# Output bias of a sequence block: GpSimd's additions to the residual replaced by 32-row products into PSUM

### What does this kernel compute?

```python
y = jax.nn.sigmoid(z) * x_s4
attn = y @ W_out + b_out
x = layernorm(x + attn)
h = layernorm(x) * ln_gamma + ln_beta
z = silu(h @ dequant(fc1_q) + fc1_bias) @ dequant(fc2_q) + fc2_bias
x = layernorm(x + (x + 0.5 * z))
```

### What does the change do?

The bias is held as a high and a low fp16 half, and one row of ones (times the scale of the PSUM values) stands at partitions 0, 32, 64 and 96 of an otherwise zero tile. Before the second block of the output projection, eight products of 32 rows by 512 columns add the bias to the four banks, each bank from its own group of 32 rows of TensorE. VectorE makes the halves once, between two weight splits of the first rounds. GpSimd's additions are gone, and `residual` waits for the loaded x.

```diff
+        bias_hl = sb("bias_hl", [P, 2, D], F16)
+        bias_one = sb("bias_one", [P, P], F16)
...
+            def setup_bias():
+                dve.wait_ge(s_pool0, 4)
+                for t in range(TT):
+                    nc.vector.memset(bias_one[32 * t:32 * t + 1, :], GATE_SCALE * W_SCALE).then_inc(s_bias, 1)
+                nc.vector.tensor_copy(bias_hl[:, 0, :], bout).then_inc(s_bias, 1)
+                dve.wait_ge(s_bias, TT + 1)
+                nc.vector.tensor_tensor(bias_hl[:, 1, :], bout, bias_hl[:, 0, :],
+                                        ALU.subtract).then_inc(s_bias, 1)
...
             def residual(c, t):
                 dve.wait_ge(s_o_ps, nth(c, 4, t + 1))
-                dve.wait_ge(s_xb, nth(c, 4, t + 1))
+                dve.wait_ge(s_xres_in, nth(c, 16, 16))
...
                 setup_ct()
+                setup_bias()
                 split_piece(5)
...
-            def x_bias(c, t):
-                pool.wait_ge(s_xres_in, nth(c, 16, 16))
-                nc.gpsimd.tensor_tensor(xr[:, t, :], xr[:, t, :], bout[:, :], ALU.add).then_inc(s_xb, 1)
...
-                    if R.has_m:
-                        for t in X_BIAS.get(s, ()):
-                            x_bias(R.m, t)
...
+            nc.gpsimd.memset(bias_one[:, :], 0.0).then_inc(s_pool0, 1)
...
-                if e < GATE_POOL - 1 + TT:
-                    x_bias(0, e - GATE_POOL + 1)
...
+            def out_bias():
+                for part in range(2):
+                    for t in range(TT):
+                        rows = slice(32 * t, 32 * t + 32)
+                        nc.tensor.matmul(acc_bank[t][:, :], bias_one[rows, :], bias_hl[rows, part, :],
+                                         start=False, stop=False, tile_position=(32 * t, 0))
...
             def out_proj(c, k, t, before):
...
+                if k == 1 and t == 0:
+                    out_bias()
```

More of the change, by code:

```diff
@@ L82 @@
 STEP_X1B = 8
-X_BIAS = {13: (0, 1), 16: (2, 3)}
 STEP_PREP = 14
@@ L180, in seq_block_kernel @@
         dp_sc = par[:, COL_DP:COL_DP + KE]
-        bout = sb("bout", [P, D], F32)
+        bias_hl = sb("bias_hl", [P, 2, D], F16)
+        bias_one = sb("bias_one", [P, P], F16)
         b2_sc = sb("b2_sc", [P, KD], F32)
@@ L241, in seq_block_kernel @@
         s_xres_in = sem("x_loaded")
-        s_xb = sem("x_plus_bias")
+        s_bias = sem("bias_rows_set")
         s_xp_ps = sem("xp_psum")
@@ L298, in seq_block_kernel @@
         ct_raw = f_ring[0:3 * NS, 0:2, :, :].rearrange("p a b c -> p (a b c)").bitcast(F32)
+        bout = f_ring[:, 2, :, :].rearrange("p a b -> p (a b)").bitcast(F32)
         x_first = [xr, zT]
@@ L444, in _ @@
             for dst, src in ((a_sb[:, :, :], a_d), (selu[:, :], selu_d), (selh[:, :, :, :], selh_d),
-                             (ct_raw, ct_d), (ident[:, :], ident_d), (bout[:, :], bout_d)):
+                             (ct_raw, ct_d), (ident[:, :], ident_d), (bout, bout_d)):
                 sp.dma_start(dst, src).then_inc(s_const, 16)
@@ L1160, in _ @@
             nc.gpsimd.memset(ct3[:, :], 0.0).then_inc(s_pool0, 1)
+            nc.gpsimd.memset(bias_one[:, :], 0.0).then_inc(s_pool0, 1)
             pool.wait_ge(s_const, 16 * 7)
-            pool.wait_ge(s_pool0, 3)
+            pool.wait_ge(s_pool0, 4)
             for n in range(N_FLOAT, N_FLOAT + Q_POOL):
@@ L1481, in first_rounds @@
                 pe.wait_ge(s_ct, 2)
+                pe.wait_ge(s_bias, TT + 2)
                 for e in range(3):
```

### Where does the old version spend its time?

One profiled execution on the slowest core, in us unless ns is written; L12 is line 12 of the kernel. 1 busy time (PEld: TensorE's weight loads), 2 busy tenths in 40 slices (PEclk: granted clock), 3 DMA queues, 4 the chain that ended last, 5 costly groups with the idle time before them and its releaser, 6 DMA issues.

```text
span 2151.6 us, 32158 instructions
## 1 busy us (share of the span) xinstructions
PE 2078.7 (97%) x10134; PEld 912.2 (42%) x10134; DVE 1780.0 (83%) x2803; ACT 1611.8 (75%) x3204; POOL 1200.5 (56%) x971
## 2 busy tenths in 40 slices
PE   8899999999999999999999999999999999989977
PEld 3344444444444444444444444444444444434422
DVE  8877887979889788887978889788897978876777
ACT  5677778787787877778787787877778787786565
POOL 0526466473755637467373764637566373765746
PEclk9999999999999999999999999999999999999988
DMA  6400001010000101001010000100001010000000
GB/s 216 155 3 30 11 20 40 1 50 11 30 30 20 40 1 33 28 21 40 1 50 11 30 30 21 34 7 31 30 20 40 1 50 11 21 20 20 21 20 20
DMA packets 15353, 68.15 MB, mean 32 GB/s; under 512 B 1952, under 2 KB 3616, under 8 KB 9936
## 3 DMA queue, kind: packets, MB, share of 16 engines
q1 hardware_dynamic: 15184, 66.10, 8.8%
HBM read 49.32 MB, written 16.78 MB: 31 GB/s over the span
## 4 chain that ended last, share of the span: by engine, by line
PE 76%; DVE 10%; issue 8%; ACT 2%; POOL 2%; DMA 1%; DVEq 0%; SPq 0%; ACTq 0%; POOLq 0%
PE work L1180 9%; PE work L1303 9%; PE work L1181 9%; PE work L1182 9%; PE work L1291 8%; PE work L1292 8%; PE work L1304 8%; PE acc L1180 4%; PE acc L1182 4%; PE acc L1181 4%; DVE ffn_tmp L916 3%; DVE xT_ring L809 2%; DVE zT L936 2%; PE acc L1239 1%; PE work L1252 1%
## 5 line engine op out<-in xcount | busy, mean ns | idle before, releaser
L916 DVE SCALAR_TENSOR_TENSOR ffn_tmp<-work,par,ffn_tmp 128x512 f32<-128x512 f32 x768 | 574.1, 748 | 162.9 <-PE work L1292 130.6
L1114 POOL TENSOR_TENSOR zT<-zT,tmp 128x512 f32<-128x512 f32 x416 | 553.9, 1340 | 124.9 <-ACT tmp L570 121.1
L1107 POOL TENSOR_TENSOR f_ring<-ffn_tmp,f_ring 128x512 f16<-128x512 f32 x256 | 297.2, 1161 | 462.6 <-ACT f_ring L555 462.5
L936 DVE SCALAR_TENSOR_TENSOR zT<-work,par,zT 128x512 f32<-128x512 f32 x544 | 404.0, 746 | 130.1 <-PE work L1304 128.3
L570 ACT ACTIVATE tmp<-work,par 128x512 f32<-128x512 f32 x416 | 284.3, 684 | 256.9 <-PE work L1304 255.6
L1303 PE MATMUL work<-f_ring,q 128*128 128x512 f16 x1024 | 389.8, 381 | 11.1 <-DVE zT L936 1.5
L1291 PE MATMUL work<-nT,q 128*128 128x512 f16 x1024 | 390.2, 381 | 9.4 <-ACT tmp L533 2.5
L1292 PE MATMUL work<-nT,q 128*128 128x512 f16 x1024 | 389.1, 380 | 0.0
L1304 PE MATMUL work<-f_ring,q 128*128 128x512 f16 x1024 | 388.1, 379 | 0.0
L1180 PE MATMUL work<-xT_ring,win 128*128 128x512 f16 x992 | 376.7, 380 | 5.7 <-DVE xT_ring L809 3.5
L1181 PE MATMUL work<-xT_ring,win 128*128 128x512 f16 x992 | 376.1, 379 | 0.0
(11 more groups left out here) (109 smaller groups left out, 2748.0 us busy)
## 6 DMA issues: line engine op xcount, KB each, us to landing
xr<-x_dram SPq DMA_DIRECT2D x16, 1024.0 KB, 4.8
out_dram<-x1b SPq DMA_DIRECT2D x15, 1024.0 KB, 3.8
conv_acc<-xT_dram SPq DMA_DIRECT2D x28, 512.0 KB, 3.8
x1b<-q_dram SPq DMA_DIRECT2D x4, 1024.0 KB, 4.9
ffn_tmp<-q_dram SPq DMA_DIRECT2D x4, 1024.0 KB, 4.9
ffn_tmp<-win_dram SPq DMA_DIRECT2D x2, 1024.0 KB, 9.0
xr<-xT_dram SPq DMA_DIRECT2D x2, 512.0 KB, 5.2
x1b<-win_dram SPq DMA_DIRECT2D x2, 512.0 KB, 6.9
```

Of the source, the lines that this page charges most:

```text
L916: nc.vector.scalar_tensor_tensor(fa[:, s % 2, :], bank(c, "fc1", (s, g))[:, :], col(COL_S1 + KD * s + g), fa[:, s % 2, :], ALU.mult, ALU.a ...
L936: nc.vector.scalar_tensor_tensor(zT[:, m, :], src[:, :], scale, zT[:, m, :], ALU.mult, ALU.add).then_inc(s_zd, 1)
L1107: nc.gpsimd.tensor_tensor(f_ring[:, s % 3, 1, :], fs[:, s % 2, :], f_ring[:, s % 3, 0, :], ALU.subtract).then_inc(s_flo, 1)
L1114: nc.gpsimd.tensor_tensor(zT[:, m, :], zT[:, m, :], tmp[:, m - 2, :], ALU.add).then_inc(s_zp, 1)
```

### How long did it take before?

| | |
|---|---|
| median of 3 runs | 2156.31 us (2154.25 to 2157.25) |
| the profiled execution, its time and its span | 2154.14 us, 2151.6 us |
| TensorE busy (10134 products) | 2078.7 us, 97% |
| VectorE busy | 1780.0 us, 83% |
| ScalarE busy | 1611.8 us, 75% |
| GpSimd busy | 1200.5 us, 56% |
| of that, the 64 bias additions (L1093) | 82.0 us |
| mean granted clock of TensorE, as a share of full speed | 0.992 |

### What happened to the run time?

The kernel needs nearly the same time, 0.26% more.

The changed kernel takes 2160.29 us against 2156.1 us: a ratio of 1.0026, with a 95% interval of 1.0015 to 1.0036. It is slower by 4.2 us (3.2 to 7.8 us by the interval). One of its nine runs took 2426.75 us, at a mean granted clock of 0.844 where the others have 0.99, and is left out of the ratio. The profiled execution has a span of 2157.2 us, 5.6 us more than before.

The account below looks back on a forecast made before the run. The prediction took TensorE to bound the kernel where the change acts; 9 us for products in 16 chunks and 1.5 us for the set-up made about +10.5 us, so 2167 us, with a range of 2160 to 2178 us.

Parts of the forecast that it names:

- The products' price: TensorE, each chunk: eight products in four overlapping row groups cost 0.43 us plus 0.1 to 0.2 us, 0.55 us.
- going in and out: TensorE around the group of eight products: an extra 0.1 to 0.2 us a chunk.
- The set-up: VectorE, first rounds: two operations of 0.7 us or less and four small ones ahead of the chain, 1.5 us.
- The failed step: Whole rounds: removing GpSimd's 82 us of additions frees nothing on the path that sets the end; TensorE waits 0.3 us.
- The other side: First and last rounds: VectorE's operations run shorter, giving back most of 7 us; about 2156 us; within 0.2% given 0.09.

### Why was the prediction right in its direction and high in its sum?

The forecast was 2167 us, 10.5 us slower, in a range of 2160 to 2178 us. Measured are 2160.29 us, 4.2 us slower, 0.3 us inside the low end. That it lies inside is luck: four of the other runs of the changed kernel took 2159.0 to 2159.7 us, and a term of about 6 us was missing from the sum.

**The main cause.** The kernel is slower because TensorE, which is never free for long in a round, got eight more products a chunk at 0.645 us, and because VectorE's set-up of the bias halves delayed the first rounds. It is slower by only 4.2 us because removing GpSimd's additions removed a hole of 0.435 us in TensorE's stream (two starts that lay 0.65 us apart in place of 0.215 us) in each of 13 rounds. With GpSimd's additions put back beside the products, the kernel took 2168.99 us, 13.1 us slower than before; with the second pair of additions merely left out of the old kernel, and no products, it took 2149.85 us, 6.0 us faster than before.

**The products' price: right mechanism, nearly right size.** The forecast read from narrow fp32 products already in the trace that four groups of the array work at once, and took 0.43 us for two slots and 0.1 to 0.2 us for going in and out, 0.55 us in all. Measured are 0.645 us: in place of 1.72 us for eight in a row, 2.7 times as fast, with 0.10 us going in and 0.54 us up to the next full product. The Trainium skill says in TensorEngine Tiling, section Key Properties, that different tiles can load weights and multiply in parallel, and that changing the tiling mode drains TensorE; the trace agrees with the first by the 2.7 times, and the 0.10 us ahead of the group and the 0.11 us over two slots behind it have the sign of the second. One reading behind the price was loose: the 0.215 us that TensorE lost ahead of the narrow fp32 products was taken for a cost of going in, but in the chain of waits of the kernel before these products (start 317.62 us) are released by an operation of VectorE that ends at 317.58 us, so that loss was at least in part a wait.

**The set-up: right.** Forecast were 1.5 us, from two operations of at most 0.7 us and four small ones on VectorE, ahead of a chain that GpSimd and TensorE wait for. GpSimd's first gate product came 1.8 us later (82.69 against 80.89 us), and with the set-up moved into a wait of VectorE it came at 81.09 us.

**The failed step: that the additions on GpSimd free nothing on the path that sets the end.** The prediction took the one wait of TensorE in a round, 0.3 us for VectorE's last split of the next x (the fp32 values less their fp16 high half), as the proof that there was nothing to gain, and never asked what made that split late. It was GpSimd's additions. The split took 1.57 us beside GpSimd's second pair of additions and 0.68 us without it. It started at 370.78 us; the second addition ended at 371.80 us; the split ended at 372.35 us, 0.55 us later, about as if it had waited for the addition's end. TensorE wanted it at 372.05 us, one slot after the start of the product before (371.84 us). So an engine that is idle for 44% of the span reached the critical path, through VectorE, which is idle for 17% of it, and only in one place of the round: without the first pair of additions the kernel took 2155.38 us, the same as before (2155.88 us), although this takes away as many additions.

The Trainium skill states the mechanism in SBUF — State Buffer, section Summary: rules for kernel authors: when a VectorE instruction has two SBUF inputs and a GpSimd instruction reads SBUF, the second one to issue blocks fully until the first finishes. The trace agrees: the split has two SBUF inputs and began during the second addition, and its 1.57 us fit an operation held to that addition's end.

**The wait was also undersized.** The row of waits gave 0.27 us a round, 3.5 us in 13, because it counts from the modelled end of the product before; start to start the hole is 0.435 us. That the whole of it comes back is shown by the rounds: 13 of them took 1680.06 us without the second pair and 1685.72 us with it, 5.66 us or 13 times 0.435 us.

**The sum, from the two profiled executions:** up to the first turn from one round to the next that the chain of waits shows the changed kernel is 2.27 us later (187.97 and 190.24 us), of which 1.8 us already stand at GpSimd's first gate product. The next 13 rounds take 2.62 us more; 13 times 0.645 us less the 5.66 us of the holes are 2.7 us. From the last of these turns to the end it is 0.71 us more (277.91 and 278.62 us), for two chunks' products of 1.29 us. Together that is 5.6 us. The difference of the medians, 4.2 us, has an interval of 3.2 to 7.8 us that holds it.

**The other side.** The strongest way to no change was that VectorE's operations get shorter in the first and last rounds without GpSimd's additions, and give back most of the price. The means was right, the place mostly wrong: the gain came in the middle rounds, at one point of the turn. The last rounds gave a little, and by GpSimd itself: TensorE's waits there for GpSimd's `zT` fell from 5.3 to 4.6 us in every kernel without the second pair of additions, and stayed at 5.3 us in the others.

**What stays open.** How the delay of the first rounds beyond the 1.8 us divides between the first chunk's products, other waits and the granted clock (below) isn't settled. The times alone don't settle what the set-up costs either: with it moved back the kernel took 2158.66 us, 1.6 us less, but the intervals of the two overlap.

### What carries over to other kernels?

Work taken off an engine that doesn't bound was worth nothing here by its sum and a lot by its place: for the one wait that the bound engine has in a round, look at the operation that ends it, compare its duration with its usual one, and see what GpSimd does at that moment. Here leaving two additions out at that place gave 6 us, more than half of what the new products cost; an addition moved to another point of the queue would be the cheaper thing to try first (this was not run). And read a hole from start to start: the wait row showed 0.27 of 0.435 us here.

### What did the runs show of the hardware that was not expected?

- A VectorE operation of 0.68 us (fp32 minus fp16 to fp16, 128x512) took 1.57 us while GpSimd added two fp32 tiles. A weight split of 2.29 us took 3.98 us beside a GpSimd conversion of 1.90 us that had started 0.06 us before it. In the changed kernel the same split started 0.39 us ahead of the conversion; there the split kept its 2.29 us and the conversion took 3.66 us. The one that started second was the one that got longer. The split and the conversion in the changed kernel:

```profile
53.26 2.29 DVE L805 SCALAR_TENSOR_TENSOR wout<-ffn_tmp,wout 128x2048 f16<-128x2048 f32 x1
53.65 3.66 POOL L1139 TENSOR_SCALAR q<-x1b 128x2048 f16<-128x2048 int32 x1 [51.34 <-DMA x1b<-q_dram]
```

- Eight products of 32 rows by 512 columns, in four row groups and two rounds of them, cost 0.645 us of TensorE's stream, against 0.215 us for one product of 128 rows.
- The granted clock of TensorE in the first rounds differed between executions. In the kernel before, it was 1.00 in every stretch of 4 us up to 124 us. In the changed kernel it was 0.61 in the stretch from 40 to 44 us and 0.58 from 88 to 92 us, each time after TensorE had been busy for only part of the stretch ahead (2.11 of 4 us, 0.88 of 4 us). But the kernel before had been busy for 1.96 of 4 us ahead of the first of these stretches and kept 1.00. From 89 us on the starts were 0.43 us apart, not 0.215 us, that is 1.2 and not 2.4 GHz. Stretches of the changed kernel (busy time by engine in each, then the granted clock):

```profile
36.00:40.00 4.00, 2.11 (x10) 0.78 (x8) 4.00 (x8) 3.00 (x6) 0.00 (x0) 1.00 0.00 0
40.00:44.00 4.00, 2.87 (x16) 0.68 (x16) 4.00 (x5) 1.79 (x3) 0.00 (x0) 0.61 0.01 2
...
84.00:88.00 4.00, 0.88 (x19) 0.52 (x20) 1.56 (x2) 3.68 (x11) 3.29 (x2) 1.00 0.49 147
88.00:92.00 4.00, 4.00 (x12) 1.28 (x10) 0.24 (x1) 2.71 (x8) 2.38 (x2) 0.58 0.27 115
```

  Without the first pair of additions, and with GpSimd's first gate product at the same time as in the kernel before (80.95 and 80.89 us), the old kernel had a granted clock of 0.59 from 40 to 44 us and 0.64 from 84 to 88 us, and its first turn of a round came at 189.01 us, not 187.97 us. An estimate from this is about 1 us of one execution for the clock.
